# One-hot passes in another chunk order, 44 of 48 gathers ahead of the first dots, and two groups turned ahead of tile 1's dots

## The diff under test

Four things change. Full passes go through the chunks as 2 to 7, 0, 1, on VectorE and on TensorE, and the subtractions for `table_lo` of passes 2 and 3 stand together after the one-hots of pass 2 (before: those of 1 and 2 after pass 1). GpSimd issues 20 gathers before its first wait for a pass (before 17), and 44 instead of 40 of the 48 ahead of the wait for a tile's dots; the dots of tile 0 wait until all 44 have landed. The last four wait for the dots of tile 1 and have a memset of 256 columns before each. And two groups of tile 2 are turned ahead of tile 1's dots, while the third group of tile 3 is turned, and moved by ScalarE, inside layer 1 instead of after layer 2.

```diff
-FREE_GATHERS = 17
+FREE_GATHERS = 20
 GATHERS_A_PASS = 5
+LATE_GATHER = 44
+BREATH = 256
-PAUSES = {(3, 1): 1, (3, 2): 2}
-LANDED = {0: [(2, 2), (3, 0)], 2: [(3, 1)]}
+PAUSES = {(3, 2): 1}
+LANDED = {0: [(3, 0), (3, 1)]}
-LO_AFTER = [[0], [1, 2]] + [[p + 1] for p in range(2, NP - 1)] + [[]]
+LO_AFTER = [[0], [1], [2, 3]] + [[p + 1] for p in range(3, NP - 1)] + [[]]
+ORDER = [[0, 1] if n == LONG_CHUNKS else [2, 3, 4, 5, 6, 7, 0, 1] for n in CHUNKS_OF]
 def last_use(p, c):
     for q in range(p - 1, -1, -1):
         if c < CHUNKS_OF[q]:
-            return CHUNKS_BEFORE[q] + c + 1
+            return CHUNKS_BEFORE[q] + ORDER[q].index(c) + 1
...
                         k = t * len(GATHERED) + n
+                        if k >= LATE_GATHER:
+                            if k > LATE_GATHER:
+                                pool.wait_ge(breathed, k - LATE_GATHER)
+                            nc.gpsimd.memset(breath[:], 0.0).then_inc(breathed, 1)
...
                 activate1(t)
-                if t == 0:
-                    for g in range(2, NG):
-                        move_group(t + 2, g)
+                for g in range(2, NG):
+                    move_group(t + 2, g)
                 if t + 1 < TILES:
                     evacuate(t + 1, 0, 2)
                 activate2(t)
-                if t >= 1:
-                    for g in range(2, NG):
-                        move_group(t + 2, g)
...
-                for c in range(DVE_CHUNKS[p]):
+                for c in ORDER[p]:
+                    if c == ACT_CHUNK:
+                        continue
...
-                for c in range(n):
+                made_by_dve = [c for c in ORDER[p] if c != ACT_CHUNK]
+                for c in ORDER[p]:
...
             dots(0)
             layer1_dense(0)
-            dots(1)
             turn(2, 0)
             turn(2, 1)
+            dots(1)
             layer1(0, range(H1_ACT))
...
                 layer1(t, range(H1_ACT))
+                for g in range(2, NG):
+                    turn(t + 2, g)
                 layer1(t, (H1_ACT,))
                 layer2(t)
-                for g in range(2, NG):
-                    turn(t + 2, g)
```

More of the change, by code:

```diff
@@ L181, in build @@
         w1_sb = w1_slots.rearrange("p (c o) -> p c o", o=H1)
+        breath = sb("breath", [P, BREATH])
         rows = sb("rows", [P, GATHER_RING, len(GATHERED), DIM])
@@ L211, in build @@
         ids_in = sem("ids_in")
+        breathed = sem("breathed")
         ids_row_in = [sem(f"ids_row_in{i}") for i in range(IDS_RING)]
@@ L581, in pick @@
                     else:
-                        pe.wait_ge(onehot_ready["vector"], DVE_BEFORE[p] + c + 1)
+                        pe.wait_ge(onehot_ready["vector"], DVE_BEFORE[p] + made_by_dve.index(c) + 1)
                     for i in range(2):
                         last = nc.tensor.matmul(sums[i], table_hi[:, p % 2, i, c, :], onehot[:, c, i, :],
-                                                start=first and c == 0, stop=False)
+                                                start=first and c == ORDER[p][0], stop=False)
                 last.then_inc(hi_used, 1)
@@ L594, in low @@
                     return nc.tensor.matmul(sums[i], table_lo[:, p % 2, i, c, :],
-                                            onehot[:, c, i, :], start=False, stop=last_one and c == n - 1)
+                                            onehot[:, c, i, :], start=False, stop=last_one and c == ORDER[p][-1])
                 if p < NP - 1:
-                    for c in range(n):
+                    for c in ORDER[p]:
                         low(0, c)
```

## The program it belongs to

```python
e = jnp.stack([tbl_f[ids[:, f]] for f in range(26)], axis=1)      # 512 x 26 x 128, float32
c = jnp.concatenate([dense[:, None, :], e], axis=1)               # 512 x 27 x 128
z = jnp.einsum('bnd,bmd->bnm', c, c)[:, TRIU_I, TRIU_J]           # 351 dots of each sample
h = jnp.concatenate([dense, z, dense], axis=1)                    # 512 x 607
h = jnp.maximum(h @ W_top1 + b_top1, 0.0)                         # 512
h = jnp.maximum(h @ W_top2 + b_top2, 0.0)                         # 256
y = h @ W_top3                                                    # 512 x 1
```

## Where the time went without the edit

| what | us |
|---|---|
| time, median of 3 runs (lowest, highest) | 126.14 (125.83, 126.47) |
| profiled execution: its time, its span | 126.14, 124.3 |
| busy in the span: PE, DVE, ACT, POOL | 107.7, 84.7, 78.4, 53.2 |
| one gather on POOL, median; idle between two that follow each other | 1.022; 0.30 |
| DVE idle before the one-hots of the first full pass, ended by PE's low products of pass 0 | 1.89 |
| PE idle ahead of each half of tile 1's dots, ended by DVE's copies into z | 1.11, 1.78 |
| low products of the last pass end, dots of tile 0 start | 67.8, 69.23 |

### Its profile

One profiled execution on the slowest core, in us unless ns is written; L12 is line 12 of the kernel. 1 busy time (PEld: TensorE's weight loads), 2 busy tenths in 40 slices (PEclk: granted clock), 3 DMA queues, 4 the chain that ended last, 5 costly groups with the idle time before them and its releaser, 6 DMA issues.

```text
span 124.3 us, 2619 instructions
## 1 busy us (share of the span) xinstructions
PE 107.7 (87%) x1036; PEld 92.3 (74%) x1036; DVE 84.7 (68%) x169; ACT 78.4 (63%) x146; POOL 53.2 (43%) x57
## 2 busy tenths in 40 slices
PE   0069969999999999999999896499799979999991
PEld 0055648688888888888888786599789958999980
DVE  5366999999999997998741599449604960475011
ACT  4095926995979989796783399369606680347020
POOL 3277889785288778848745000047004700000000
PEclk9999999999999999999999999999999999999999
DMA  2899999489694868951111000001000100000000
GB/s 72 270 399 401 384 381 397 161 225 375 183 353 135 298 232 262 357 206 46 44 28 55 1 5 0 5 15 49 26 0 22 46 21 5 0 0 8 0 0 1
DMA packets 5582, 17.00 MB, mean 137 GB/s; under 512 B 1474, under 2 KB 1730, under 8 KB 5443
## 3 DMA queue, kind: packets, MB, share of 16 engines
q1 hardware_dynamic: 3890, 13.64, 29.9%
q0 software_dynamic: 1536, 3.15, 8.7%
q10 hardware_dynamic: 144, 0.05, 0.4%
HBM read 16.83 MB, written 0.00 MB: 135 GB/s over the span
## 4 chain that ended last, share of the span: by engine, by line
PE 69%; DVE 14%; DMA 6%; issue 4%; POOL 2%; ACT 1%; SPq 0%
PE acc_ps L584 10%; PE acc_ps L594 10%; PE dots_ps L584 9%; PE dots_ps L594 9%; PE dots_ps L652 9%; PE acc_ps L679 9%; DVE z L334 8%; DMA table_raw<-picked_tables 4%; PE turn_ps L693 3%; DVE onehot L487 3%; PE acc_ps L693 3%; PE turn_ps L625 3%; PE acc_ps L670 2%; DMA rows<-tbl,ids_sb 2%; POOL rows L316 2%
## 5 line engine op out<-in xcount | busy, mean ns | idle before, releaser
L316 POOL DMA_INDIRECT rows<-tbl,ids_sb x48 | 52.3, 1089 | 45.2 <-PE turn_ps L625 22.4
L487 DVE TENSOR_SCALAR onehot<-ids_row,row_number 128x1024 fp32r<-128x1024 int32 x49 | 33.2, 746 | 3.9 <-PE acc_ps L594 2.9
L584 PE MATMUL acc_ps<-onehot,table_hi 128*128 128x512 f32 x68 | 18.6, 426 | 7.4 <-ACT table_hi L357 7.4
L357 ACT ACTIVATE z<-dots_ps 30x128 f32<-30x128 f32 (+5 forms) x80 | 19.7, 246 | 7.5 <-PE dots_ps L652 6.3
L334 DVE COPY z<-dots_ps 30x128 f32<-30x128 f32 (+5 forms) x80 | 21.0, 263 | 4.6 <-PE dots_ps L652 1.7
L584 PEld LDWEIGHTS acc_ps<-onehot,table_hi 128*128 128x128 f32 x68 | 13.6, 205 | 11.5 <-issue 7.2
L652 PE MATMUL dots_ps<-cols 128*64 128x52 f32 x512 | 16.4, 222 | 4.8 <-DVE z L334 2.9
L652 PEld LDWEIGHTS dots_ps<-cols 128*64 128x64 f32 x512 | 15.6, 138 | 6.1 <-issue 2.9
L357 ACT ACTIVATE table_hi<-table_raw 128x1024 fp32r<-128x1024 f32 (+1 forms) x16 | 15.0, 974 | 7.9 <-DMA table_raw<-picked_tables 7.9
L594 PE MATMUL acc_ps<-onehot,table_lo 128*128 128x512 f32 x68 | 17.4, 408 | 1.1 <-DVE table_lo L500 1.1
L357 ACT ACTIVATE cols<-turn_ps 128x512 f32<-128x512 f32 x10 | 11.1, 1114 | 10.6 <-PE turn_ps L625 10.6
(11 more groups left out here) (42 smaller groups left out, 71.9 us busy)
## 6 DMA issues: line engine op xcount, KB each, us to landing
table_raw<-picked_tables SPq DMA_DIRECT2D x14, 512.0 KB, 5.9
ids_row<-ids_picked SPq DMA_DIRECT2D x7, 512.0 KB, 4.6
table_raw<-w SPq DMA_DIRECT2D x1, 1536.0 KB, 6.9
rows<-tbl,ids_sb POOLq DMA_INDIRECT x48, 3.5
w_sb<-w SPq DMA_DIRECT2D x1, 512.0 KB, 10.3
table_raw<-picked_tables SPq DMA_DIRECT2D x2, 128.0 KB, 5.0
dense_sb<-dense SPq DMA_DIRECT2D x1, 256.0 KB, 9.5
ids_sb<-ids ACTq DMA_DIRECT2D x1, 52.0 KB, 4.3
```

The lines of the kernel that those rows point to most:

```text
L316: nc.gpsimd.indirect_dma_start(rows[:, t % GATHER_RING, n, :], None, tables[f][:, :], index).then_inc(rows_in[t][g], 16)
L357: return nc.scalar.activation(dst, src, ACT.Copy)
L487: nc.vector.tensor_scalar(onehot[:, c], ids_row[:, pair % IDS_RING], row_number[first_row][:, c:c + 1], None, ALU.is_equal).then_inc(oneho ...
L584: last = nc.tensor.matmul(sums[i], table_hi[:, p % 2, i, c, :], onehot[:, c, i, :], start=first and c == 0, stop=False)
```

## Timing with the edit

New time over old: 0.9831, so faster.

| | kernel before | changed kernel |
|---|---|---|
| median of 12 executions (lowest, highest), us | 126.07 (125.75, 126.47) | 126.27 (123.76, 127.69) |
| ratio, executions at a granted clock of 1.00 | | 0.9831 (95% interval 0.9800 to 0.9861) |
| executions with a mean granted clock of 0.973 to 0.986 | none | 10 of 12 |

The ratio compares only the executions in which TensorE's granted clock stayed at its upper level, 2 of the 12, of 123.76 and 124.12 us; over all executions the change moved the median by +0.2 us. Four more executions in a later session took 124.52 to 125.86 us, beside 125.44 us for the kernel before in that session; two of the four, of 124.74 and 124.86 us, were at full clock. That is 0.6 to 0.7 us less than before, and not the 2.1 us of the ratio above.

The account below looks back on a forecast made before the run. The prediction took the picks as bound by TensorE, with tile 0's dots then waiting for the 44th gather. Its terms, +0.9 - 1.0 - 0.6 = -0.7 us, took 126.14 to 125.4 us, range 124.4 to 126.5.

Parts of the forecast that it names:

- the picks: One-hot products ahead of tile 0's dots: end 2 to 3 us earlier, none of it reaching the end.
- the last gather: GpSimd's last needed gather goes out at about 67.4, so tile 0's dots start near 70.1, not 69.23: +0.9 us.
- the count of collisions: Gathers beside table_lo subtractions take 1.50, not 1.02 us; two such subtractions fell into halts before: 1.0 us added.
- The step on the turns: Turns and their copies moved into earlier waits behind tile 0's dots: -1.0 us and -0.6 us.
- two groups of gathered rows turned ahead of tile 1's dots: Two turns of 1.09 us and their copies fit into a wait ahead of tile 1's dots: -1.0 us.
- the third group inside layer 1: Turned before layer 1's last block, ends the 1.11 us wait ahead of tile 3's dots, about 0.5 left: -0.6 us.
- The strongest way to slower: Packed gathers collide with every subtraction for twice the price; 44th lands 3 us later than the 40th did: 127.5 us.

## Review

### Why the prediction was wrong

**What sets the time.** In each trace that has the change's gathers and turns, it takes 53.4 us from the start of tile 0's dots to the end of the span if the clock stays at 1.00: 120.6 - 67.20 with the wait for the gathers taken out, 122.6 - 69.21 with 10 extra transposes on TensorE in the gap ahead of the dots, 123.9 - 70.47 with 22 of them, 123.1 - 69.67 with the old chunk order. The kernel before took 124.3 - 69.23 = 55.1 us. Where TensorE waits for the gathers, the span is thus the landing of the 44th, plus 53.4 us, plus what the clock costs. The profiled execution of the change is 70.15 + 53.4 + 1.6 = 125.1 us; another one, with the clock at half for a shorter stretch, is 69.94 + 53.4 + 0.7 = 124.0 us.

**Main cause of the measured gain.** Of the 2.1 us that the full-clock executions gained (ratio 0.9831), 1.7 lie behind the start of tile 0's dots (55.1 against 53.4 us). The remaining 0.4 us would be an earlier start: the two spans of 121.9 and 122.3 us less 53.4 give starts at 68.5 and 68.9 us. That is worked out and not seen in a trace, and it rests on two executions. It did not come back: the two at full clock in the later session, of 124.74 and 124.86 us beside 125.44, give starts of 69.5 and 69.6 us by the same working, about 1.0 us later than the 68.5 us that the kernel before has there (123.6 - 55.1).

**Main cause of the unmoved median.** The change runs into a wait that costs the clock. The picks' products ended 2.8 us sooner and the last awaited gather landed 0.9 us later, so that TensorE stood still for 4.35 instead of 0.60 us; the granted clock fell from 2.4 to 1.2 GHz, tile 0's dots took 6.05 instead of 3.94 us, and the rest came 1.6 us later. With the gap filled by 22 transposes the dots started no earlier (70.47 us) and took 3.94 us again, though that kernel's median, 125.92 us, is no better than the 125.83 of before beside it. For the ten executions below full clock I estimate starts of 69.9 to 71.0 us, from their spans less 53.4 us and less what the clock cost in the two traces (0.7 us at a mean clock of 0.986, 1.6 us at 0.973): 0.7 to 1.8 us later than in the trace of before. The median is unmoved because this and the clock eat the 1.7 us gained behind. With the wait for gathers removed the kernel took 121.32 us, 4.5 us under the 125.83 of before beside it, at full clock throughout. TensorE: Matmul & The Clock Gate (Part 1: The HAM clock gate) in the Trainium skill says that the array's clock is set by how busy it has been of late, and is the lower one when idle; the trace agrees, with 0.50 granted from 68 us on after a stop at 65.8.

**The step that failed for the median: the picks** (one-hot products that end 2 to 3 us earlier, of which nothing reaches the end). The first trace has 2.8 us; the four traces of kernels with the new order that were taken later have 1.2 to 1.8 us, with TensorE stopped for 0.65 to 1.5 us by ScalarE's one-hot in the second full pass, so the size is right in one of five. What failed is that the sum puts the idle time left in front of the dots at nothing beyond the later start, without a reason: I never asked what a longer idle time does to the clock, and it cost 0.7 and 1.6 us on the chain in the two traces. Whether the chunk order also moves the last gather is open. With the old order and all else of the change the ratio was 1.0043, against 0.9993 with the new order and the gap filled, but the intervals touch (1.0017 to 1.0069, and 0.9961 to 1.0025). The 41st gather was held for TensorE's last pass in traces of either order (0.71 and 0.67 us).

**The step that failed for the ratio: the last gather** (tile 0's dots start near 70.1 instead of 69.23 us, +0.9 us). The traced execution has 70.15, and the count of collisions was right: seven gathers were lengthened beside the subtractions for `table_lo` instead of five, for 1.4 us more and not 1.0. Beside them a gather took 1.49 to 2.27 us, mostly 1.02 otherwise. SBUF — State Buffer (Who interferes with whom) in the Trainium skill says that a VectorE instruction with two inputs from SBUF contends with a GpSimd instruction that reads SBUF, since both need a shared port. That fits the lengthened gathers; but the same section infers that the making of a DMA's descriptors is spared by such an instruction, and no run here tests the port by itself, so the cause stays open. What was wrong is to take one start for all executions. The starts behind the landing differed from run to run by over a microsecond (69.21 to 70.47 in the traces with the new order that wait for it), because the first gather goes out at 4.55 to 5.19 us, and the last 61.6 to 62.8 us behind it, as the collisions fall. The comparison at full clock keeps the executions in which the wait did not cost the clock; as I read it, those with a short one. They are not simply those in which the gather lands first: an execution of 124.52 us at a clock of 0.986 gives a start of 68.6 us by this working, and it lost the clock where two with later starts kept it. For the two of them the term was about -0.4 us, by the working above, and not +0.9. This is the mis-sized term: 1.3 us, nearly all that lies between the 125.4 us forecast and the 123.9 us that the ratio gives. For the other executions +0.9 was about right, and the two at full clock in the later session took 0.6 to 0.7 us less than before, as forecast. So how far off the forecast looks depends on which executions are compared, and that the median of all, 126.27 us, lies in the stated range is luck: it is there by a price of the clock that the sum lacks.

**The step on the turns** (two groups of gathered rows turned ahead of tile 1's dots, -1.0 us; the third group inside layer 1, -0.6 us) held nearly: from the second half of tile 1's dots to tile 2's dots -0.82 us (9.85 to 9.03), from there to tile 3's dots -0.45 us (13.72 to 13.27). Two groups turned ahead, alone in the kernel before, gave 0.6 us. A further 0.44 us came where nothing was forecast: from the last matmuls to the end of the span it took 2.46 instead of 2.90 us. With the turns alone it stayed at 2.88, so it came with another part of the change. Some 0.3 us of it is SyncE's last wait, for TensorE's instruction sequencer, 0.2 instead of 0.5 us; what shortened that is open. The sum, 1.7, is the 1.6 forecast by another route.

**The strongest way to slower** (packed gathers collide for twice the price, 127.5 us) did not occur in that form. Times up to 127.69 us did occur; by the estimate above a late gather and the clock made them together.

### What to carry to other kernels

Before an engine is made to finish sooner ahead of a wait, look at which wait ends last there: time gained in front of it only turns into idle time, and on TensorE idle time can cost the clock of the work behind it. A wait put in "to keep transfers apart" is a term of the sum like any other: without it this kernel took 121.32 us, 4.5 us less than before, and with it 126.27 us beside 126.07, or 124.80 beside 125.44 in another session; and the dots took 3.94 us with gathers beside them as without. Where executions differ in their granted clock, a ratio over those at full clock describes only the lucky ones; read the median of all beside it. And one trace of such a kernel is one draw: the picks' gain was 2.8 us in the first and 1.2 to 1.8 us in four others.

### What the hardware showed beyond what was expected

- Idle times of 0.60, 0.70, 0.95 and 1.85 us ahead of tile 0's dots left the granted clock around them at 1.00 in the traces; with 3.09 and 4.35 us it fell to 0.50, at about 71 and at 68 us. In the case of 3.09 us it fell only after the dots had begun.
- The price in the chain was smaller than in the instruction: the dots took 2.11 us longer (6.05 - 3.94), the copies into z and what hangs on them came 1.59 us later (11.59 - 10.00).
- Most gathers cost GpSimd 0.94 to 1.06 us, a few up to 1.4 us. Beside `table_lo` subtractions of 1.1 us it was 1.49 or 1.97 us, and 2.09 to 2.27 us once in each of three traces; a gather that had begun before the subtraction still took 1.02 us.
- With 22 transposes in the idle time ahead of the dots the granted clock stayed at 1.00 there, and 7 of 10 executions had 0.998 to 1.00 over all.
